# A fused attention and mixture-of-experts kernel: one shared-expert tile, three weight splits, the row list and the last loads put elsewhere in the order

## Chip, cores and metric

The kernel runs on one core of a Trainium2 chip. The metric is the time of one execution on the device, in microseconds. The program text is a set of hand-ordered instruction streams, one for each engine, that meet through semaphores.

## What is computed

The reference takes 1024 tokens (4 x 256) of width 256. It first adds a gated attention block with 8-bit projections, then a gated mixture-of-experts block, the part that this case is about:

```python
x = x + tanh(g_xattn) * xattn(layernorm(x), ctx, ...)
# then, with xf = layernorm(x), T = 1024 tokens, H = 256
scores  = sigmoid(xf @ w_router)                  # 8 experts
top_vals, top_idx = top_k(scores, 2)              # two experts for each token
combine = scatter(top_vals / sum(top_vals))
out     = sum_e combine[:, e] * ((silu(xf @ w1[e]) * (xf @ w3[e])) @ w2[e])    # F = 176
shared  = (silu(xf @ ws1) * (xf @ ws3)) @ ws2                                  # FS = 352
x = x + tanh(g_ffn) * (out + shared)
```

## The kernel before, in words

**Attention** takes the first 444 us or so: 32 items (4 batches x 8 groups), each of some 11 us, and TensorE is busy nearly all of the time. It is not touched.

**Split numbers.** A float32 factor is kept as a high part (float16) and a tail (bfloat16), and a product is three matmuls (`split3`). The expert weights lie in HBM in 12 chunks of 1024 columns. SyncE loads chunk q into the ring buffer q % 4 once chunk q - 4 has been split (L310 to L318). ScalarE copies the high parts (`weight_heads`, into `whi`) and VectorE subtracts the tails (`weight_tails`, into `wlo`). Chunks 0 to 2 hold the shared expert, and expert e ends in chunk 3, 4, 5, 6, 8, 9, 10, 11 for e = 0 to 7. Chunks 0 to 4 are split during the last attention items, chunk 5 on its own, and chunk AHEAD + b in turn b of the block loop.

**The shared expert** is worked in two halves h of 512 tokens and three tiles j of its 352 hidden columns. k = 3h + j counts them. `up(h, j, par)` makes two products of 6 matmuls of 512 columns each into two PSUM banks, ScalarE takes silu of the first (`silu_out`), VectorE multiplies (`hidden`, into `hfull`), ScalarE and VectorE split the result (`hidden_heads`, `hidden_tails`), and `down(h, j, par)` adds 12 matmuls of 256 columns into banks 6 and 7. `sums_out(h)` then adds banks 6 and 7 to the residual `x_sb`.

**Routing.** VectorE ranks the tokens for each expert (`slots`). TensorE turns the ranks into a list of rows by 16 small matmuls, `block_rows` writes that list (`row_at`), and `weight_map` writes where in `whi` the weights of each block lie (`weight_at`). TensorE reads that address into a register (`address(b)`).

**23 blocks of 128 rows.** GpSimd fetches the rows of all 23 blocks by indirect DMA (`fetch_rows`, L1691), one after another, and only then sends the 23 results (`send_sums`, L1696), also one after another, each when ScalarE has copied the block's result out of PSUM (`block_out`). For block b TensorE does `block_transposes`, `block_up`, `hidden_transposes` and `block_down`, and each stage goes through ScalarE and VectorE (`block_heads`, `block_tails`, `block_silu`, `block_hidden`, `block_hidden_heads`, `block_hidden_tails`). Loop turn b holds: up of b, hidden transposes of b - 1, down of b - 2, row transposes of b + 2.

**The end.** When all results are in HBM, SyncE loads them back, 8 loads of 256 KB, two for each quarter of the tokens: quarter q lands in `y_in[q]`. Quarters 0 and 1 are added to `x_sb` on VectorE (`expert_sums`, L1594, with the routing shares as factors). Quarters 2 and 3 are added on TensorE, as products with diagonal matrices of the shares, into banks 6 and 7, where the shared half 1 is summed too. Then `sums_out(1)` adds both banks, and four stores of 256 KB (L340) write the output, in the order of the quarters.

The order that the change touches is, on TensorE, L652 to L731; on ScalarE, L956 to L1007; on VectorE, L1514 to L1605; on SyncE, L332.

Of the kernel before, what the change touches and what calls it, by code (L numbers as in the profile page):

```python
# [27 lines left out]
B, S, H = 4, 256, 256  # L28
# [17 lines left out]
ST = (FS + P - 1) // P  # L46
# [5 lines left out]
BLOCKS = 23  # L52
WHOLE = 1.5 * 2.0 ** 23
MID = (B - 1) * S // P
HALVED = 3
AHEAD = 6

V_IN, V_LNW, V_LNB, V_AFF, V_SMOOTH = 0, 8, 10, 12, 20
NV = V_SMOOTH + 4 * G
# [2 lines left out]
def build(nc, x, ctxT, wall, wp, vecs, scal, wr, ffn, consts, places, tri, lanes, rows_hbm, sums_hbm, out):  # L62
    with ExitStack() as ctx:
# [141 lines left out]
        def bank(n, cols=512, first=0, rows=P):  # L205
            return ps[0:rows, n, first:first + cols]
# [12 lines left out]
        s = {n: sem(n) for n in names}  # L219
# [46 lines left out]
        def experts_ready(eng, b):  # L266

            q = (EBASE + (min(b, E - 1) + 1) * EW - 1) // SLOT
            heads_done(eng, q)
            tails_done(eng, q)  # L270
# [7 lines left out]
        def _(sp):  # L278
# [50 lines left out]
            heads_done(sp, CHUNKS - 1)  # L329
            tails_done(sp, CHUNKS - 1)  # L330
            y_rows = sums_hbm.rearrange("(k n p) d -> p k n d", p=P, k=2)
            for n in range(4):  # L332
                for k in range(2):
                    sp.dma_start(y_in[n][:, k], y_rows[:, k, 2 * n:2 * n + 2, :]).then_inc(ld_y[n], 16)
            for n in range(4):
# [10 lines left out]
        def _(pe):  # L346
            def mm(o, lhsT, rhs, start, stop, **k):
                return nc.tensor.matmul(o, lhsT, rhs, start=start, stop=stop, **k)  # L348
# [265 lines left out]
            def down(h, j, par):  # L614

                k = h * ST + j
                pe.wait_ge(s["f_hlo"], k + 1)
                wc = slice(j * UW + 2 * H, j * UW + 3 * H)
                for t in range(4):
                    o = bank(6 + t // 2, H, (t % 2) * H)  # L620
                    hh, hl = hhi[par][:, t * P:(t + 1) * P], hlo[par][:, t * P:(t + 1) * P]

                    mm(o, hh, whi[:, wc], j == 0 and t % 2 == 0, False, skip_group_check=True)
                    mm(o, hh, wlo[:, wc], False, False, skip_group_check=True)
                    last = mm(o, hl, whi[:, wc], False, j == ST - 1, skip_group_check=True)
                last.then_inc(s["f_down"], 1)
# [28 lines left out]
                for k in range(2):  # L655
                    last = mm(bank(5, BLOCKS), in_lane[:, k, n, :], in_block[:, k, n, :], n == 0 and k == 0, n == NT - 1 and k == 1)
            last.then_inc(s["f_rank"], 1)
            pe.wait_ge(s["f_map"], 1)
            at_reg = {}

            def address(b):
                at_reg[b] = pe.value_load(weight_at[0:1, b:b + 1], min_val=EBASE, max_val=EBASE + (E - 1) * EW)

            address(0)
            down(0, 1, 1)
            down(0, 2, 0)

            def block_transposes(b):

                pe.wait_ge(ld_row[b % 8], 16 * (b // 8 + 1))  # L670
                wait(pe, "g_xlo", b - 1)
                for c in range(C):
                    last = nc.tensor.transpose(bank(b % 2, P, c * P), xg[b][:, c * P:(c + 1) * P], ident)  # L673
                last.then_inc(s["g_xT"], 1)

            def block_up(b):

                if b < E:
                    experts_ready(pe, b)
                pe.wait_ge(s["g_xlo"], b + 1)  # L680
                wait(pe, "g_h", b - 1)
                for c in range(C):
                    wc = bass.ds(at_reg[b] + c * 2 * F, 2 * F)
                    last = split3(bank(2 + b % 2, 2 * F), xhi[b % 2][:, c * P:(c + 1) * P], xlo[b % 2][:, c * P:(c + 1) * P], whi[:, wc], wlo[:, wc], c == 0, c == C - 1)
                last.then_inc(s["g_up"], 1)
# [18 lines left out]
                last.then_inc(s["g_dn"], 1)  # L704

            block_transposes(0)
            block_transposes(1)
            for b in range(BLOCKS + 2):
                if b < BLOCKS:
                    block_up(b)  # L710
                if b + 1 < BLOCKS:
                    address(b + 1)
                if 1 <= b <= BLOCKS:
                    hidden_transposes(b - 1)
                if b >= 2:
                    block_down(b - 2)
                if b + 2 < BLOCKS:
                    block_transposes(b + 2)
            pe.wait_ge(s["g_y"], BLOCKS)
            up(1, 0, 1)  # L720
            up(1, 1, 0)
            down(1, 0, 1)
            up(1, 2, 1)
            down(1, 1, 0)
            pe.wait_ge(s["f_diag"], 8)
            for n in range(4):
                if n % 2 == 0:
                    pe.wait_ge(ld_y[2 + n // 2], 32)
                for k in range(2):
                    mm(bank(6 + n // 2, H, (n % 2) * H), diag[:, n, k, :], y_in[2 + n // 2][:, k, n % 2, :], False, False, skip_group_check=True)  # L730
            down(1, 2, 1)  # L731


        @block.scalar
        def _(act):
# [224 lines left out]
            scores_out(1, MID, NT)  # L960
            silu_out(2, 0)
            weight_heads(5)
            hidden_heads(1, 1)
            hidden_heads(2, 0)

            def block_heads(b):

# [20 lines left out]

            block_heads(0)
            block_heads(1)  # L990
            for b in range(BLOCKS + 2):
                if b < BLOCKS:
                    block_silu(b)
                if 1 <= b <= BLOCKS:
                    block_hidden_heads(b - 1)
                if b >= 2:
                    block_out(b - 2)
                if b + 2 < BLOCKS:
                    block_heads(b + 2)
                if AHEAD + b < CHUNKS:  # L1000
                    weight_heads(AHEAD + b)
            silu_out(3, 1)
            silu_out(4, 0)
            hidden_heads(3, 1)
            hidden_heads(4, 0)
            silu_out(5, 1)
            hidden_heads(5, 1)  # L1007
# [3 lines left out]
        def _(dve):  # L1011
# [475 lines left out]

            def hidden(k, par):

                wait(dve, "f_hhi", k - 1)  # L1490
                dve.wait_ge(s["f_h3"], k + 1)
                dve.wait_ge(s["f_silu"], k + 1)
                V.tensor_tensor(hfull[par], bank(UP_BANK[par][1]), silu[par], ALU.mult).then_inc(s["f_h"], 1)
# [27 lines left out]
            route_first(1, late_)  # L1521
            route_second(1, late_)
            slots(late_)
            weight_map()
            block_rows()
            hidden(1, 1)
            hidden(2, 0)
            hidden_tails(1, 1)
            hidden_tails(2, 0)

            def block_tails(b):

# [14 lines left out]
                V.tensor_tensor(hTlo[b % 2], bank(4 + b % 2, H), hThi[b % 2], ALU.subtract).then_inc(s["g_hlo"], 1)  # L1547

            def sums_out(h):
                dve.wait_ge(s["f_down"], (h + 1) * ST)  # L1550
                for r in range(2):
                    v = x_sb[:, (2 * h + r) * 512:(2 * h + r + 1) * 512]
                    V.scalar_tensor_tensor(v, bank(6 + r), gate[:, 1:2], v, ALU.mult, ALU.add).then_inc(s["f_sum"], 1)

# [10 lines left out]
                V.tensor_scalar(diag[:, n, k, :], ident, shares[:, k, 4 + n:5 + n], None, ALU.mult).then_inc(s["f_diag"], 1)  # L1565

            block_tails(0)
            block_tails(1)
            sums_out(0)
            weight_tails(5)  # L1570
            for b in range(BLOCKS + 2):
                if b < BLOCKS:
                    block_hidden(b)
# [20 lines left out]
                        ins = V.scalar_tensor_tensor(v, y_in[q][:, k, n, :], gates[:, k, 2 * q + n:2 * q + n + 1], v, ALU.mult, ALU.add)  # L1594
                        ins.then_inc(s["f_add"], 1)

            hidden(3, 1)
            hidden_tails(3, 1)
            hidden(4, 0)
            hidden_tails(4, 0)  # L1600
            expert_sums(0)
            hidden(5, 1)
            hidden_tails(5, 1)
            expert_sums(1)
            sums_out(1)  # L1605


# [157 lines left out]
```

## Time and profile before

| | us |
|---|---|
| median of 3 runs | 553.28 (552.95 to 554.07) |
| the profiled execution | 553.36 |
| its span | 551.5 |
| TensorE matmul busy | 494.6 (90%) |
| VectorE busy | 449.5 (81%) |
| ScalarE busy | 382.6 (69%) |
| GpSimd busy | 297.9 (54%) |
| HBM read and written | 25.46 MB, 6.16 MB |

The span is what the profile's rows cover. The profiled execution took 1.86 us more than its span. Times in rows are microseconds from the start of the span. A line number in a row is that of the instruction's text, so a helper's line stands for all that call it: L348 is every plain matmul, L737 every ScalarE copy. Some times in the span help in reading: attention ends at about 454, the row list is written at 469, the block loop begins at 477.6 and its last product ends at 530.2, the loads of the results are issued from 534.7, and the last store from 548.9.

### The profile page before, as it was taken

The numbers are of one execution on the slowest core, as the hardware profiler recorded it, in microseconds if no ns is written. First come the engines' busy times: TensorE is split into PE (matmuls) and PEld (weight loads), VectorE is DVE, ScalarE is ACT, GpSimd is POOL, SyncE is SP. The second block draws the span as 40 slices with busy tenths as digits, with TensorE's granted clock in tenths as the row PEclk, the third lists the DMA queues.
The fourth block names the chain that finished last, engine by engine and source line by source line (L and its number), as shares of the span: only waits on it lengthen the run. The fifth ranks groups of instructions, "written<-read, shape, count | busy, mean of one in ns | idle before, by whom it ended". The sixth has DMA issues, their size and how long they took to land.

```text
span 551.5 us, 12596 instructions
## 1 busy us (share of the span) xinstructions
PE 494.6 (90%) x4344; PEld 397.2 (72%) x4349; DVE 449.5 (81%) x1010; ACT 382.6 (69%) x1055; POOL 297.9 (54%) x345
## 2 busy tenths in 40 slices
PE   3978557799999999999999999999999985789986
PEld 3856556578888888888888788888888753467754
DVE  5976877788888888888889899989999978686634
ACT  1547776678778877887788777888888764376641
POOL 1111025566756675667566757776677520787740
PEclk9989796899999999999999999999999999799999
DMA  7734852310000000000000000000110421354225
GB/s 268 203 103 119 262 172 82 92 40 2 2 2 3 0 2 2 2 2 1 2 2 1 2 1 1 2 2 1 41 40 8 147 77 40 97 175 98 85 69 187
DMA packets 16561, 33.61 MB, mean 61 GB/s; under 512 B 2958, under 2 KB 9618, under 8 KB 16499
## 3 DMA queue, kind: packets, MB, share of 16 engines
q1 hardware_dynamic: 14290, 27.69, 16.6%
q0 software_dynamic: 2208, 5.12, 3.3%
q8 instruction: 36, 0.59, 0.5%
q14 instruction: 27, 0.21, 0.1%
HBM read 25.46 MB, written 6.16 MB: 57 GB/s over the span
## 4 chain that ended last, share of the span: by engine, by line
PE 75%; DVE 10%; DMA 3%; ACT 3%; issue 3%; SPq 2%; POOL 2%; DVEq 0%; POOLq 0%; ACTq 0%
PE ps L348 59%; PE ps L449 7%; PE ps L500 5%; PE ps L506 2%; DMA ring<-in_wall 2%; PE ps L692 1%; DVE wlo L1064 1%; DMA ring<-sums 1%; POOL rstd L1627 1%; SPq L302 1%; SPq L301 1%; PE ps L673 1%; DVE plo L1324 1%; DVE late L1384 1%; DVE negmax L1173 1%
## 5 line engine op out<-in xcount | busy, mean ns | idle before, releaser
L1642 POOL TENSOR_SCALAR late<-late,rinv 128x256 f32<-128x256 f32 x128 | 71.1, 568 | 88.9 <-DVE rinv L1181 88.9
L348 PE MATMUL ps<-whi,xq 128*128 128x128 f16 (+1 forms) x512 | 92.2, 247 | 1.8 <-DVE wlo L1064 1.1
L348 PE MATMUL ps<-wlo,xq 128*128 128x128 bf16 (+1 forms) x512 | 89.0, 247 | 0.0
L1633 POOL TENSOR_TENSOR qklo<-q,late 128x512 bf16<-128x512 f32 x64 | 74.2, 1159 | 17.3 <-DVE late L1161 17.3
L834 ACT ACTIVATE late<-ps,negmax 128x256 f32<-128x256 f32 x128 | 59.6, 471 | 33.9 <-DVE negmax L1173 33.9
L1627 POOL TENSOR_TENSOR rstd<-var,mhalf 128x10 f32<-128x10 f32 x32 | 64.1, 2004 | 27.5 <-DVE var L1144 27.5
L737 ACT ACTIVATE q<-ps,aff 128x512 f32<-128x512 f32 (+2 forms) x98 | 71.4, 730 | 9.2 <-PE ps L449 5.0
L348 PE MATMUL ps<-late,vuse 128*128 128x256 f32 x256 | 69.4, 398 | 1.0 <-ACT late L737 1.0
L449 PE MATMUL ps<-cst,xn 128*128 128x128 f32 x320 | 53.5, 284 | 9.7 <-DVE xn L1152 5.1
L348 PE MATMUL ps<-phi,catq 128*128 128x256 f16 x256 | 57.7, 273 | 1.2 <-DVE catq L1215 1.2
L348 PE MATMUL ps<-plo,catq 128*128 128x256 bf16 x256 | 57.6, 273 | 0.0
L348 PEld LDWEIGHTS ps<-late,vuse 128*128 128x128 f32 x256 | 44.9, 194 | 16.4 <-ACT late L737 11.4
L348 PEld LDWEIGHTS ps<-whi,xq 128*128 128x128 f16 x512 | 50.4, 99 | 6.1 <-issue 1.7
L348 PEld LDWEIGHTS ps<-wlo,xq 128*128 128x128 f16 x512 | 50.4, 98 | 3.8
L1140 DVE TENSOR_REDUCE var<-sq 128x10 f32<-128x1280 f32 x32 | 47.5, 1485 | 6.8 <-ACT sq L811 6.8
L348 PE MATMUL ps<-cst,ring 128*128 128x128 f32 x256 | 34.6, 300 | 15.3 <-DMA ring<-in_wall 15.3
L737 ACT ACTIVATE late<-ps 128x512 f32<-128x512 f32 (+1 forms) x72 | 43.3, 603 | 6.7 <-PE ps L348 6.4
L737 ACT ACTIVATE late<-ps,sm 128x256 bf16<-128x256 f32 x64 | 26.9, 471 | 29.7 <-PE ps L348 29.7
L348 PEld LDWEIGHTS ps<-cst,ring 128*128 128x128 f32 x256 | 34.0, 216 | 16.1 <-issue 9.5
L348 PE MATMUL ps<-whi,plo 128*128 x184 | 43.2, 293 | 2.3 <-issue 1.2
L1173 DVE TENSOR_REDUCE negmax<-ps 128x2 f32<-128x512 f32 x64 | 43.4, 679 | 0.6 <-PE ps L348 0.6
L449 PEld LDWEIGHTS ps<-cst,xn 128*128 128x128 f32 x320 | 34.4, 144 | 12.1 <-DVE xn L1152 5.2
(205 smaller groups left out, 1335.4 us busy)
## 6 DMA issues: line engine op xcount, KB each, us to landing
ring<-in_wall SPq DMA_DIRECT2D x16, 512.0 KB, 3.8
ring<-in_ffn SPq DMA_DIRECT2D x11, 512.0 KB, 3.8
ring<-in_wp SPq DMA_DIRECT2D x8, 512.0 KB, 4.4
ring<-sums SPq DMA_DIRECT2D x8, 256.0 KB, 4.7
rows<-stage SPq DMA_DIRECT2D x2, 768.0 KB
x_sb<-in_x SPq DMA_DIRECT2D x1, 1024.0 KB, 5.5
vxhi<-phi SPq DMA_DIRECT2D x8, 128.0 KB, 2.3
vxlo<-plo SPq DMA_DIRECT2D x8, 128.0 KB, 2.4
```

Of the source, the lines that this page charges most:

```text
L301: sp.dma_start(vxhi[to, b * G * D:(b + 1) * G * D], vshi[rows, b // 2, :]).then_inc(s["ld_vx"], 16)
L348: return nc.tensor.matmul(o, lhsT, rhs, start=start, stop=stop, **k)
L449: last = nc.tensor.transpose(bank(bk, P, h * S + t * P), xn[:, par, blk * D:(blk + 1) * D], ident)
L500: last = nc.tensor.transpose(bank(3 + h, P, tc * S + t * P), prob[:, (2 * h + t) * S + tc * P:(2 * h + t) * S + (tc + 1) * P], ident)
L506: last = nc.tensor.transpose(bank(6, P, h * P), probx[:, 2 * h * SC:(2 * h + 2) * SC], ident)
L737: return nc.scalar.activation(o, i, ACT.Identity, **k)
L834: last = nc.scalar.activation(prob[:, n * S:(n + 1) * S], bank(3 + h, S, (n % 2) * S), ACT.Exp, bias=negmax[:, n:n + 1], accum_out=rsum[:, ...
L1140: V.tensor_reduce(var[:, :], flat_sq[:, :].rearrange("p (g d) -> p g d", d=D), AX, ALU.add).then_inc(s["red_done"], 1)
L1173: V.tensor_reduce(negmax[:, 2 * h:2 * h + 2], bank(3 + h).rearrange("p (t s) -> p t s", t=2), AX, ALU.max, negate=True).then_inc(s["max_do ...
L1627: PL.tensor_tensor(rstd[:, :], var[:, :], mhalf[:, :], ALU.pow).then_inc(s["pow_done"], 1)
L1633: PL.tensor_tensor(qklo[:, cols], q32[:, cols], qk[:, cols], ALU.subtract).then_inc(s["qlo_done"], 1)
L1642: last = PL.tensor_scalar(prob[:, cols], prob[:, cols], rinv[:, n:n + 1], 1.0, ALU.mult, ALU.mult)
```

## The change

TensorE does `up(1, 0, 1)`, the first tile of the second shared half, before `down(0, 1, 1)`, and not after the blocks. `block_transposes(0)` and the reading of the first weight address come between the two remaining downs. Block 1's up waits for `hidden(3, 1)`, which reads the same banks. After the blocks `up(1, 1, 0)` waits for the last block's hidden values alone, not for its results. The products with the diagonals are cut in two: quarter 2 before the last down, quarter 3 after it, with a count of its own, and `sums_out(1)` waits for each bank by itself. SyncE loads the quarters in the order 2, 3, 0, 1. VectorE writes the row list ahead of the weight map, splits chunks 5, 6 and 7 ahead of the block loop (in before chunk 5), and adds quarter 0 after the last shared tile's tails. ScalarE's order follows.

```diff
--- before.py
+++ after.py
@@ -53,7 +53,7 @@
 WHOLE = 1.5 * 2.0 ** 23
 MID = (B - 1) * S // P
 HALVED = 3
-AHEAD = 6
+AHEAD = 8
 
 V_IN, V_LNW, V_LNB, V_AFF, V_SMOOTH = 0, 8, 10, 12, 20
 NV = V_SMOOTH + 4 * G
@@ -329,7 +329,7 @@
             heads_done(sp, CHUNKS - 1)
             tails_done(sp, CHUNKS - 1)
             y_rows = sums_hbm.rearrange("(k n p) d -> p k n d", p=P, k=2)
-            for n in range(4):
+            for n in (2, 3, 0, 1):
                 for k in range(2):
                     sp.dma_start(y_in[n][:, k], y_rows[:, k, 2 * n:2 * n + 2, :]).then_inc(ld_y[n], 16)
             for n in range(4):
@@ -655,15 +655,13 @@
                 for k in range(2):
                     last = mm(bank(5, BLOCKS), in_lane[:, k, n, :], in_block[:, k, n, :], n == 0 and k == 0, n == NT - 1 and k == 1)
             last.then_inc(s["f_rank"], 1)
-            pe.wait_ge(s["f_map"], 1)
             at_reg = {}
 
             def address(b):
                 at_reg[b] = pe.value_load(weight_at[0:1, b:b + 1], min_val=EBASE, max_val=EBASE + (E - 1) * EW)
 
-            address(0)
+            up(1, 0, 1)
             down(0, 1, 1)
-            down(0, 2, 0)
 
             def block_transposes(b):
 
@@ -677,6 +675,8 @@
 
                 if b < E:
                     experts_ready(pe, b)
+                if b == 1:
+                    pe.wait_ge(s["f_h"], ST + 1)
                 pe.wait_ge(s["g_xlo"], b + 1)
                 wait(pe, "g_h", b - 1)
                 for c in range(C):
@@ -704,6 +704,9 @@
                 last.then_inc(s["g_dn"], 1)
 
             block_transposes(0)
+            pe.wait_ge(s["f_map"], 1)
+            address(0)
+            down(0, 2, 0)
             block_transposes(1)
             for b in range(BLOCKS + 2):
                 if b < BLOCKS:
@@ -716,19 +719,25 @@
                     block_down(b - 2)
                 if b + 2 < BLOCKS:
                     block_transposes(b + 2)
+            pe.wait_ge(s["g_h"], BLOCKS)
+            up(1, 1, 0)
             pe.wait_ge(s["g_y"], BLOCKS)
-            up(1, 0, 1)
-            up(1, 1, 0)
             down(1, 0, 1)
             up(1, 2, 1)
             down(1, 1, 0)
             pe.wait_ge(s["f_diag"], 8)
-            for n in range(4):
-                if n % 2 == 0:
-                    pe.wait_ge(ld_y[2 + n // 2], 32)
-                for k in range(2):
-                    mm(bank(6 + n // 2, H, (n % 2) * H), diag[:, n, k, :], y_in[2 + n // 2][:, k, n % 2, :], False, False, skip_group_check=True)
+
+            def share_products(q):
+
+                pe.wait_ge(ld_y[q], 32)
+                for n in range(2 * q - 4, 2 * q - 2):
+                    for k in range(2):
+                        last = mm(bank(4 + q, H, (n % 2) * H), diag[:, n, k, :], y_in[q][:, k, n % 2, :], False, q == 3 and k == 1, skip_group_check=True)
+                return last
+
+            share_products(2)
             down(1, 2, 1)
+            share_products(3).then_inc(s["f_down"], 1)
 
 
         @block.scalar
@@ -960,8 +969,11 @@
             scores_out(1, MID, NT)
             silu_out(2, 0)
             weight_heads(5)
+            weight_heads(6)
             hidden_heads(1, 1)
             hidden_heads(2, 0)
+            weight_heads(7)
+            silu_out(3, 1)
 
             def block_heads(b):
 
@@ -988,6 +1000,7 @@
 
             block_heads(0)
             block_heads(1)
+            hidden_heads(3, 1)
             for b in range(BLOCKS + 2):
                 if b < BLOCKS:
                     block_silu(b)
@@ -999,9 +1012,7 @@
                     block_heads(b + 2)
                 if AHEAD + b < CHUNKS:
                     weight_heads(AHEAD + b)
-            silu_out(3, 1)
             silu_out(4, 0)
-            hidden_heads(3, 1)
             hidden_heads(4, 0)
             silu_out(5, 1)
             hidden_heads(5, 1)
@@ -1487,7 +1498,7 @@
 
             def hidden(k, par):
 
-                wait(dve, "f_hhi", k - 1)
+                wait(dve, "f_hlo", k - 1)
                 dve.wait_ge(s["f_h3"], k + 1)
                 dve.wait_ge(s["f_silu"], k + 1)
                 V.tensor_tensor(hfull[par], bank(UP_BANK[par][1]), silu[par], ALU.mult).then_inc(s["f_h"], 1)
@@ -1521,12 +1532,15 @@
             route_first(1, late_)
             route_second(1, late_)
             slots(late_)
+            hidden(1, 1)
+            block_rows()
             weight_map()
-            block_rows()
-            hidden(1, 1)
             hidden(2, 0)
             hidden_tails(1, 1)
             hidden_tails(2, 0)
+            weight_tails(5)
+            weight_tails(6)
+            hidden(3, 1)
 
             def block_tails(b):
 
@@ -1547,8 +1561,8 @@
                 V.tensor_tensor(hTlo[b % 2], bank(4 + b % 2, H), hThi[b % 2], ALU.subtract).then_inc(s["g_hlo"], 1)
 
             def sums_out(h):
-                dve.wait_ge(s["f_down"], (h + 1) * ST)
                 for r in range(2):
+                    dve.wait_ge(s["f_down"], (h + 1) * ST + h * r)
                     v = x_sb[:, (2 * h + r) * 512:(2 * h + r + 1) * 512]
                     V.scalar_tensor_tensor(v, bank(6 + r), gate[:, 1:2], v, ALU.mult, ALU.add).then_inc(s["f_sum"], 1)
 
@@ -1565,9 +1579,10 @@
                 V.tensor_scalar(diag[:, n, k, :], ident, shares[:, k, 4 + n:5 + n], None, ALU.mult).then_inc(s["f_diag"], 1)
 
             block_tails(0)
+            weight_tails(7)
             block_tails(1)
             sums_out(0)
-            weight_tails(5)
+            hidden_tails(3, 1)
             for b in range(BLOCKS + 2):
                 if b < BLOCKS:
                     block_hidden(b)
@@ -1594,13 +1609,11 @@
                         ins = V.scalar_tensor_tensor(v, y_in[q][:, k, n, :], gates[:, k, 2 * q + n:2 * q + n + 1], v, ALU.mult, ALU.add)
                         ins.then_inc(s["f_add"], 1)
 
-            hidden(3, 1)
-            hidden_tails(3, 1)
             hidden(4, 0)
             hidden_tails(4, 0)
-            expert_sums(0)
             hidden(5, 1)
             hidden_tails(5, 1)
+            expert_sums(0)
             expert_sums(1)
             sums_out(1)
```

## Rows read from the trace of the kernel before

**Rows 1.** Chain of waits that ended last: start, duration, what; 470 to 478, then the end.
```profile
471.32 4.89 PE ps L348 x24
...
531.75 2.81 DMA sums<-plo,xn
...
537.15 5.15 DMA ring<-sums
```

**Rows 2.** Timeline of GpSimd: start, duration, line, operation, and idle time with its releaser.
```profile
469.58 1.22 POOL L1691 DMA_INDIRECT phi<-rows,xn  x1 [12.45 <-DVE xn L1486]
...
487.47 1.90 POOL L1691 DMA_INDIRECT phi<-rows,xn  x1 [0.30 <-issue]
489.67 0.94 POOL L1691 DMA_INDIRECT phi<-rows,xn  x1 [0.30 <-issue]
...
527.41 0.98 POOL L1696 DMA_INDIRECT sums<-plo,xn  x1 [1.13 <-ACT plo L737]
529.18 0.98 POOL L1696 DMA_INDIRECT sums<-plo,xn  x1 [0.79 <-ACT plo L737]
```

**Rows 3.** Timeline of VectorE around the start of the blocks.
```profile
469.11 0.17 DVE L1486 TENSOR_SCALAR xn<-ps 128x23 uint32<-128x23 f32 x1
...
476.88 0.75 DVE L1534 TENSOR_TENSOR plo<-ps,plo 128x256 bf16<-128x256 f32 x2 [4.96 <-ACT plo L737]
...
487.32 1.23 DVE L1319 TENSOR_TENSOR wlo<-ring,whi 128x1024 bf16<-128x1024 f32 x1 [0.16 <-ACT whi L737]
```

**Rows 4.** Timeline of ScalarE just before the blocks.
```profile
476.46 0.66 ACT L737 ACTIVATE plo<-ps 128x256 f16<-128x256 f32 x2 [5.27 <-PE ps L673]
```

**Rows 5.** Timeline of TensorE: row list, shared downs, hidden transposes L692 of blocks 0, 6, 20.
```profile
468.22 0.56 PE L348 MATMUL ps<-xn,late 128*128 128x23 f16 x16 [2.10 <-DVEq L1475]
471.32 0.40 PE L348 MATMUL ps<-whi,kxlo 128*128 128x256 f16 x1 [2.53 <-DVE kxlo L1498]
...
480.39 0.44 PE L692 MATMUL ps<-cst,sq 128*128 128x128 f32 x2 [0.37 <-DVE sq L1542]
...
486.44 0.32 PE L348 MATMUL ps<-whi,plo 128*128 x1 [0.58 <-issue]
...
495.13 0.41 PE L692 MATMUL ps<-cst,sq 128*128 128x128 f32 x2
...
525.15 0.41 PE L692 MATMUL ps<-cst,sq 128*128 128x128 f32 x2
```

**Rows 6.** Engines' busy time by stretch; granted TensorE clock after POOL, then DMA share, GB/s.
```profile
468.00:470.00 2.00, 0.56 (x16) 0.47 (x16) 1.79 (x7) 0.09 (x1) 0.42 (x1) 0.71 0.00 0
475.50:476.50 1.00, 1.00 (x10) 0.81 (x8) 0.00 (x0) 0.04 (x1) 0.70 (x2) 0.92 0.26 90
35.33:38.74 3.41, 3.19 (x11) 1.75 (x11) 1.80 (x5) 1.21 (x1) 0.00 (x0) 0.50 0.03 11
...
530.65:535.85 5.20, 5.15 (x23) 2.27 (x24) 0.69 (x1) 1.64 (x3) 1.78 (x2) 1.00 0.06 8
```

**Rows 7.** DMA issues at 535.11, 537.15, 538.17 and a fetch at 482.92: KB, us to landing.
```profile
ring<-sums SPq DMA_DIRECT2D x1, 256.0 KB, 3.0
...
ring<-sums SPq DMA_DIRECT2D x1, 256.0 KB, 5.1
...
ring<-sums SPq DMA_DIRECT2D x1, 256.0 KB, 5.5
...
phi<-rows,xn POOLq DMA_INDIRECT x1, 6.1
```

**Rows 8.** Timeline of the end, and the landing of a store (last row, DMA view).
```profile
542.43 3.69 PE L348 MATMUL ps<-ring,late 128*128 128x256 f32 x16 [0.35 <-DMA ring<-sums]
542.93 1.79 DVE L1594 SCALAR_TENSOR_TENSOR x_sb<-ring,xn,x_sb 128x256 f32<-128x256 f32 x4
...
547.47 1.41 DVE L1553 SCALAR_TENSOR_TENSOR x_sb<-ps,gate,x_sb 128x512 f32<-128x512 f32 x2 [2.76 <-PE ps L348]
...
out<-x_sb SPq DMA_DIRECT2D x2, 256.0 KB, 2.2
```

## The prediction, made before the changed kernel ran

> **What bounds the kernel now.** I read the chain of waits from its end first, then the engines' timelines where it passes, then the clock by stretches, and last the DMA landings. The end of the program is a relay. The last send of results starts on GpSimd at 531.75 and lands 2.81 us later; SyncE then issues eight loads, the sixth, at 537.15, lands at 542.3 and completes quarter 2 [rows 1]. TensorE starts the diagonal products at 542.43, they and the last down end at 547.45, and `sums_out(1)` fills 547.47 to 548.88 [rows 8]. The span ends 2.62 us after that.
>
> What sets 531.75? GpSimd works one unbroken queue from 469.58: 23 fetches, one each 1.25 us when undisturbed, then 23 sends at 1.29 us. It waits for a block's result only twice beyond its usual 0.30 us, by 0.83 and 0.49 us [rows 2]. So blocks that end earlier can bring the last send forward by only 0.83 + 0.49 = 1.32 us. After that the queue itself is the bound.
>
> Some fetches take longer. The one at 487.47 took 1.90 us and its neighbour 0.94 [rows 2]; it began inside a weight split on VectorE that ran from 487.32 to 488.55 [rows 3], and ended 0.82 us after it. All five long fetches after 481 (1.41, 1.74, 1.90, 1.48, 1.50 us) show this pattern and cost 3.3 us in all, for seven splits. So a split costs the queue 0 to 0.95 us, 0.47 on average. The Trainium skill's page "SBUF — State Buffer", section "SBUF: two separate sides", says that a VectorE operation with two SBUF inputs shuts GpSimd out of a shared port pair for its whole length; by that rule the delay ends with the split, as this trace shows.
>
> The stretch ahead of the blocks: TensorE ends the row list at 468.78, idles 2.53 us for the hidden tails, and works two downs in 4.89 us at half clock [rows 5, 1]. The granted clock fell to half at about 468.8 (0.71 over 468 to 470) and was full again from about 475.6 [rows 6].
>
> **Part 1, up(1, 0, 1) into the gap.** 24 matmuls of 512 columns took 5.20 us at full clock [rows 6], so this tile takes 2.6 us, or 5.2 at half clock. It can start at about 469.05, when `hidden(1, 1)` (0.69 us, now first behind `slots`, so 468.25 to 468.95) is done. The work ahead of 468.8 is unchanged, so I let the clock fall there again. For its return there are two bounds: 3.4 us after the fall, as in 35.33 to 38.74 where TensorE was almost always busy, or 4.3 us after work begins, as from 471.32 to 475.6 [rows 5, 6]. That gives 472.2 to 473.4, and the up ends at 473.2 to 473.9. Two downs of 1.3 us at full clock and four transposes (0.6 with the address read, whose cost the trace doesn't show apart; 0 to 0.5, I take 0.2) bring block 0's up to 476.8 to 477.5, where it was 477.56. The moved tile is paid for by idle time and clock.
>
> **Part 2, VectorE ahead of the blocks.** It sat idle for 4.96 us before 476.88 [rows 3], ScalarE for 5.27 before 476.46 [rows 4]. Into that go the splits of chunks 5 and 6 (1.21 each) and `hidden(3, 1)` (0.69), then behind block 0's tails chunk 7 (1.21), block 1's tails (0.41), `sums_out(0)` (1.40) and `hidden_tails(3, 1)` (0.69). Queued behind all these is `block_hidden(0)`, for which TensorE's first hidden transpose waits, at 480.39 in before [rows 5]. Adding up: 472.15 for the second hidden tails, 474.5 after two splits, 475.2, block 0's tails to 475.8, 477.0, block 1's tails to 477.4, sums 478.8, tails 479.45, block hidden 479.75: 0.6 earlier than before; with the slower clock return 480.5. I take 0.3 earlier (bounds -0.7, nothing hidden, to +0.7). The new wait of block 1's up for `hidden(3, 1)` (475.2) costs nothing in either case. The three ScalarE copies (1.05 each) lie in its idle time.
>
> **Part 3, chunks two turns earlier.** From block 0 to block 6 the hidden transposes lie 14.74 us apart for six blocks; from 6 to 20, 30.02 for fourteen, 2.14 each [rows 5]. So the first six lose 1.9 us. Two TensorE stalls of 0.58 and 0.60 (at 486.44, where block 4 needs chunk 8, and 491.78, chunk 10) are part of it [rows 5]. With AHEAD at 8 chunk 8 is split in turn 0 and chunk 11 in turn 3. Splits beside blocks 4 and 5 are gone, and the intervals 3.04, 3.02, 2.28 and 2.21 become some 2.1, 2.15, 2.28, 2.15: 1.9 us gained (bounds 1.2, the two stalls, and 2.2). Loads 9, 10 and 11 are issued from about 473.4, 474.6 and 477 and no longer from 480.2. They now cross the fetches of rows 2 to 6. A fetch in such a crossing landed after 6.1 us rather than 2.7 to 3.0 [rows 7]. Row 3, issued at about 474.7, would then land at 480.8, beside its transposes at about 480: 0 to 0.8 us, I take 0, as the load that crosses it is one, where three crossed that row.
>
> Blocks thus end 0.3 + 1.9 = 2.2 us earlier (bounds 0.5 and 2.9).
>
> **Part 4, the row list.** `block_rows` moves from 469.11 [rows 3] to about 468.98: 0.12 us off GpSimd's start. GpSimd's side: 1.32 + 0.12, less one more hidden tails (0.69, two SBUF inputs) that a fetch may meet: 0 to 0.55, I take 0.2. That is 1.2 us. It is less than the blocks' 2.2, so **the last send comes 1.2 us earlier**. One bound is how often the seven splits are met: by the spread of their five hits and two misses I allow 1 us each way.
>
> **Part 5, the end.** Loads land by position: second at 538.1, sixth at 542.3, eighth at 543.7 [rows 7]. All move by 1.2, and the first store (256 KB, formerly amid the loads) now comes behind them, 0 to 0.7 us, I take 0.35. Quarter 2 then lands at 536.9, quarter 0 at 540.75, quarter 1 at 542.1. TensorE ends its blocks at 527.9 and needs 2.6 + 1.4 + 2.6 + 1.4 = 8.0 us until the diagonals: 535.9. Then half of 3.69, a down of 1.4, and the other half [rows 8] from 536.9: 542.0. VectorE: quarter 0 in 1.79 from 540.75, quarter 1 in 1.79 to 544.35, `sums_out(1)` 1.41: 545.75 in place of 548.88, 3.1 us earlier. So of the 5.0 us of TensorE on the path only 1.9 goes: `expert_sums` take its place. Three stores now follow one another at 0.7 to 0.75 us instead of two, each landing in 2.2 us when two are out [rows 8]: 0 to 0.7 us more, I take 0.3. Sum: 2.8 us. The span becomes 548.7 and the time 553.36 - 2.8 = 550.6; the profiled run lies 0.08 above the median, so **550.5**.
>
> **Rivals.** (a) The blocks' whole gain arrives: splits miss the fetches, and the last send comes 2.2 us or more earlier. Then 549.5 and down to 548.3. For it: a fetch that starts just ahead of a split is not delayed. (b) The front gives nothing or the queue meets all splits, shift 0: 553.36 - 1.6 = 551.8. For it: two splits now stand back to back. (c) No change to measure: shift 0, and VectorE's 3.6 us of expert sums wait for late landings while the stores crowd (0.7), so that the change doesn't shorten the end as its new order suggests: 552.5 to 553.5. (d) Slower: back-to-back splits hold one fetch over both, and every split is met in full. Seven at 0.95, 1.2 for the pair and 0.55 for the tails are 8.4 us on the queue in place of 3.3, which moves the last send 3.7 us back: 553.36 + 3.7 - 1.6 = 555.4. It turns the sign once the delays pass about 6.3 us in all, and the measured sign at 7.4. Against it: two of seven splits met none, and the mean was half a split. The page on SBUF named above speaks against the change here: by its rule each split placed where fetches run is a lockout.
>
> A clock that falls while TensorE waits for quarter 2 would double 5.1 us of work at the end, to 547.1: it then decides over VectorE by 1.4 us and would leave 551.9, inside (b).
>
> **How the numbers follow.** About 0.2% (1.1 us) is what this kernel's measurement can tell from no change, so faster means under 552.2. Forecast (549.7 to 551.4) 0.50, (a) 0.17, (b) 0.18, (c) 0.10, (d) 0.05. The first three are faster: 0.85. The range that leaves out some 2 in 10 runs from 548.8 to 552.2: below it a part of (a), above it (c) and (d).
>
> **What would show it.** Block 0's hidden transposes near 480.1; six intervals of about 12.9 us; GpSimd with no wait over 0.30 between its first fetch and its last send, which starts near 530.5; its long fetches now between 472 and 487; the last wait of `sums_out(1)` on VectorE's own sums and not on TensorE; the last store issued near 545.8. I am wrong if GpSimd still waits for ScalarE, if its fetches sum to over 1 us more or less, or if quarters 0 and 1 land later than 541 and 542.5.

## The result, and the profile after

Over four runs the changed kernel took 548.71 us (547.19 to 549.87) and the kernel before 553.67 us. The ratio is 0.9904, 95% interval 0.9881 to 0.9927, so some 5 us faster. The forecast was 550.5 with a range of 548.8 to 552.2: right in sign, and the time lies just below the range. A second set (e1 below) gave a ratio of 0.9918 (0.9897 to 0.9940).

The profiled execution took 549.87 us, its span is 548.1, and it is the slowest of its four. Part of the scatter has nothing to do with the change. In the fourteen profiles of this study the row list's matmuls begin anywhere between 465.7 and 469.0, although TensorE and VectorE do the same work in the same order before them. So I count every profile from there: from the list's matmuls to the end of the span the kernel before takes 83.28 and 83.38 us (two profiles), the changed kernel 79.13 and 78.83. The gain so counted is 4.35 us.

TensorE's timeline, the lines that answer to [rows 5]: the row list, the moved tile, the first wait for a fetched row, and the hidden transposes of blocks 0 and 6.

```profile
468.97 0.56 PE L348 MATMUL ps<-xn,late 128*128 128x23 f16 x16 [2.10 <-DVEq L1486]
469.91 1.01 PE L348 MATMUL ps<-xq,whi 128*128 128x512 f16 x2 [0.38 <-DVE kxhi L1504]
...
478.45 0.44 PE L671 MATMUL ps<-cst,phi 128*128 128x128 f32 x2 [0.36 <-DMA phi<-rows,xn]
...
480.29 0.44 PE L692 MATMUL ps<-cst,sq 128*128 128x128 f32 x2 [0.47 <-DVE sq L1556]
...
493.30 0.41 PE L692 MATMUL ps<-cst,sq 128*128 128x128 f32 x2
```

The wait of 2.53 us in [rows 5] is gone. Block 0's hidden transposes come 11.32 us after the list's matmuls (12.17 before), and the six blocks up to block 6 then take 13.01 us (14.74 before).

The clock over three stretches, the column after POOL:

```profile
468.00:469.93 1.93, 0.58 (x17) 0.52 (x18) 1.68 (x6) 0.13 (x1) 0.00 (x0) 0.89 0.00 0
469.93:472.90 2.97, 2.97 (x8) 1.02 (x9) 2.74 (x7) 1.98 (x3) 2.30 (x2) 0.50 0.16 44
472.90:474.00 1.10, 1.10 (x7) 0.51 (x6) 1.10 (x2) 0.58 (x2) 0.94 (x1) 0.99 0.36 108
```

It fell at about 469.5 and came back at 472.9, 3.4 us later, the nearer of the two bounds.

GpSimd's timeline, to be read against [rows 2]: the first three fetches, three later ones, the first send and the last.

```profile
470.16 1.22 POOL L1704 DMA_INDIRECT phi<-rows,xn  x1 [12.27 <-DVE xn L1497]
471.68 1.08 POOL L1704 DMA_INDIRECT phi<-rows,xn  x1 [0.30 <-issue]
473.06 1.67 POOL L1704 DMA_INDIRECT phi<-rows,xn  x1 [0.30 <-issue]
...
481.30 1.23 POOL L1704 DMA_INDIRECT phi<-rows,xn  x1 [0.31 <-issue]
482.83 1.73 POOL L1704 DMA_INDIRECT phi<-rows,xn  x1 [0.31 <-issue]
...
487.40 1.47 POOL L1704 DMA_INDIRECT phi<-rows,xn  x1 [0.30 <-issue]
...
501.68 1.02 POOL L1709 DMA_INDIRECT sums<-phi,xn  x1 [0.30 <-ACT phi L746]
...
530.09 0.98 POOL L1709 DMA_INDIRECT sums<-plo,xn  x1 [0.31 <-issue]
```

No send waits beyond 0.31 us. The queue is unbroken from 470.16 to 530.09. VectorE's splits, beside which the third fetch grew long:

```profile
472.69 2.35 DVE L1330 TENSOR_TENSOR wlo<-ring,whi 128x1024 bf16<-128x1024 f32 x2
...
476.46 1.21 DVE L1330 TENSOR_TENSOR wlo<-ring,whi 128x1024 bf16<-128x1024 f32 x1
```

The fetch of 473.06 ends at 474.73, 0.82 us after the first of the two (which itself ends at 473.91): it was held over one, not over both. In every profile but those of e7 and e8 (below), a fetch that begins inside a split, at least 0.07 us after its start and at least 0.12 us before its end, ends 0.81 to 0.83 us after that split. It takes from 0.95 to 1.97 us by then. The fetch of 476.29 begins 0.17 us ahead of the split of 476.46 and takes 0.94 us, as if alone.

The end, in the timelines of TensorE, VectorE and SyncE (compare [rows 8]):

```profile
536.15 1.89 PE L348 MATMUL ps<-ring,late 128*128 128x256 f32 x8
...
539.19 1.89 PE L348 MATMUL ps<-ring,late 128*128 128x256 f32 x8
...
540.43 3.51 DVE L1609 SCALAR_TENSOR_TENSOR x_sb<-ring,xn,x_sb 128x256 f32<-128x256 f32 x8 [3.19 <-DMA ring<-sums]
...
542.26 3.40 SPq L340 DMA_DIRECT2D out<-x_sb  x4
543.86 1.41 DVE L1567 SCALAR_TENSOR_TENSOR x_sb<-ps,gate,x_sb 128x512 f32<-128x512 f32 x2
```

TensorE has not a gap from 528.35 to 541.08. VectorE waits 3.19 us for quarter 0 (`y_in[0]`, in the row as `ring`) and is then the bound: its sums end at 545.27.

Where the 4.35 us lie, in us, by means of the two profiles of each kernel:

| stretch | before | after | gain |
|---|---|---|---|
| row list's matmuls to first fetch | 1.36 | 1.19 | 0.17 |
| first fetch to first send | 32.43 | 31.50 | 0.93 |
| first send to last send | 29.79 | 28.43 | 1.36 |
| last send to first load | 2.92 | 2.20 | 0.72 |
| first load to end of VectorE's sums | 14.18 | 12.85 | 1.33 |
| from there to the end of the span | 2.65 | 2.82 | -0.17 |

### The profile page after: what moved, and what is told of

The parts are those of the page before. It is cut to its first block, busy times and chain, and to the rows that moved or that the text cites. A ratio compares the mean times of both kernels' runs of the same rounds, so it can differ in the third digit from the quotient of the medians.

```text
span 548.1 us, 12603 instructions
## 1 busy us (share of the span) xinstructions
PE 494.7 (90%) x4349; PEld 397.3 (72%) x4349; DVE 449.8 (82%) x1010; ACT 382.6 (70%) x1055; POOL 296.8 (54%) x345
## 4 chain that ended last, share of the span: by engine, by line
PE 70%; DVE 11%; issue 5%; POOL 4%; DMA 4%; ACT 3%; SPq 2%; POOLq 0%; DVEq 0%; ACTq 0%
PE ps L348 55%; PE ps L449 7%; PE ps L500 5%; POOL sums L1709 3%; PE ps L506 2%; DMA ring<-in_wall 2%; DMA ring<-sums 1%; DVE wlo L1075 1%; POOL rstd L1640 1%; SPq L302 1%; SPq L301 1%; PE ps L692 1%; DVE plo L1335 1%; DVE late L1395 1%; ACT phi L746 1%
## 5 line engine op out<-in xcount | busy, mean ns | idle before, releaser
L348 PE MATMUL ps<-whi,xq 128*128 128x128 f16 (+1 forms) x512 | 93.7, 250 | 1.9 <-DVE wlo L1075 1.1
L348 PE MATMUL ps<-wlo,xq 128*128 128x128 bf16 (+1 forms) x512 | 90.4, 250 | 0.0
L819 ACT ACTIVATE sq<-ps 128x1024 f32<-128x1024 f32 x32 | 32.8, 1025 | 14.2 <-PE ps L348 14.2
```

The source lines that it names most:

```text
L819: nc.scalar.activation(flat_sq[:, 0:8 * D], ps[:, base:base + 2, :].rearrange("p a b -> p (a b)"), ACT.Square, scale=D ** -0.5)
```

## The experiments

Times of different sets of runs are compared through the kernel before, as ratios; "counted from the list" is the span less the start of the list's matmuls.

**e1, the changed kernel again.**

> The changed kernel once more, as the yardstick for the others of this call. The first profile of it holds three gains against the kernel before, counted from the row-list matmuls: the GpSimd queue 2.4 us, the landing of the last send 0.7 us, the end behind the loads 1.2 us, less 0.2 for the stores. If all of this is the change's own, the ratio to before is 0.992 (4.2 us) again and the last send lands after some 2.1 us; if the landing of the last send only differs from run to run, it may be 2.8 us here and the gain 3.5 us.

548.30 us, ratio 0.9918. The last send again took 2.2 us to the first load. Each stretch of the table repeats within 0.3 us, the long fetches to 0.1 us (1.67, 1.22, 1.74, 1.38). One more fetch took 1.03 us where it took 0.96. How fetches meet splits is thus in the main a property of the order, not chance.

**e2, the old end on the new front.** Left out below: `sums_out(1)` waits for both banks at once again, and quarter 0 is added ahead of the last shared tile.

```diff
-            for n in (2, 3, 0, 1):
+            for n in range(4):
...
             share_products(2)
+            share_products(3).then_inc(s["f_down"], 1)
             down(1, 2, 1)
-            share_products(3).then_inc(s["f_down"], 1)
```

> The changed kernel with the old end alone: quarters loaded in the order 0, 1, 2, 3, both diagonal products in one piece ahead of the last down, sums_out(1) waiting for both banks at once, quarter 0 added ahead of the last shared tile. My theory: the end is worth 1.2 to 1.9 us, so this is that much slower than the changed kernel, with TensorE's diagonal products back on the path behind quarter 2. Rival (the expert sums on VectorE take the whole place of the diagonal products): no difference.

551.77 us, ratio 0.9975 (0.9957 to 0.9992): 3.5 us slower than the changed kernel in the same set of runs (4.0 counted from the list), twice what I expected. TensorE's timeline says why.

```profile
540.33 6.14 PE L348 MATMUL ps<-ring,late 128*128 128x256 f32 x16 [3.97 <-DMA ring<-sums]
```

The same 16 matmuls took 3.69 us in [rows 8]. With a tile less behind the blocks TensorE ran dry for 3.97 us, and the granted clock was half of full when quarter 2 landed:

```profile
538.00:540.30 2.30, 0.00 (x0) 0.00 (x1) 1.54 (x4) 0.63 (x1) 0.00 (x0) 0.60 1.04 359
540.30:542.00 1.70, 1.67 (x4) 1.42 (x5) 1.14 (x3) 0.00 (x0) 0.00 (x0) 0.50 0.42 143
542.00:544.00 2.00, 2.00 (x6) 1.53 (x6) 0.00 (x0) 0.00 (x0) 0.00 (x0) 0.50 0.38 131
```

**e5, the same with the wait filled.** This tells the clock apart from the loads and adds that run beside the products.

```diff
             down(1, 1, 0)
+            for n in range(16):
+                mm(bank(0), whi[:, 0:P], mhi[:, 0, 0:512], True, True)
             pe.wait_ge(s["f_diag"], 8)
```

> As e2_end_old (old end on the new front), with 16 more matmuls of 512 columns into an unused PSUM bank between the shared half's second down and the diagonal products, 3.5 us at full clock, where TensorE sat idle for 3.97 us. In e2 the 16 diagonal matmuls then took 6.14 us where the kernel before has 3.69. My theory now: the idle wait let TensorE's clock fall and that is 2.4 us of what the old end costs; with the wait filled they take 3.7 us again and this kernel is some 2 us faster than e2, about 549.5 us, although it does more work. Rival (the diagonal products were slowed by the loads or by the VectorE adds beside them): they stay at 6 us and the time stays at that of e2.

550.78 us, ratio 0.9944 against 0.9975: 1.7 us faster than e2 with 16 matmuls more. Counted from the list 80.93 against 82.97.

```profile
539.10 3.69 PE L348 MATMUL ps<-ring,late 128*128 128x256 f32 x16 [0.97 <-DMA ring<-sums]
```

The intervals of e2 and e5 just overlap, so it is the rows that decide: the same 16 matmuls, with the loads and adds beside them, took 3.69 and not 6.14 us. The clock was thus 1.7 to 2.4 us of what the old end costs on the new front. The other 2.0 us (80.93 against 78.98) are the order of the end itself, about what I had expected of it. The Trainium skill's page "TensorE: Matmul & The Clock Gate", section "Part 1: The HAM clock gate (the "warmup" mystery)", says that activity is what releases the throttle; the trace agrees here: with the wait filled the granted clock is 1.00 from 534 to the last product, and without it 0.50 from 540.3 to 544.

**e6, the new end on the old front** (with the new place of the row list): `up(1, 0, 1)` and its ScalarE and VectorE parts behind the blocks, AHEAD at 6, splits at their old places.

> The kernel before with the new end and the new place of the row list alone: the first shared tile of half 1 stays behind the blocks, and AHEAD is 6 with the splits at their old places. My theory: TensorE ends its last block at 530 and needs 5.2 + 1.4 + 2.6 + 1.4 us to the first diagonal product, so the new end brings 0.7 us at most, 552.3 to 553 us: the new end needs the earlier front. Rival (the parts simply add, and the end's part is the 3.5 us that undoing it cost): 549.5 us.

551.99 us, ratio 0.9968 (0.9953 to 0.9982): 1.8 us faster than before. Counted from the list 81.83, 1.5 less than before; the row list gives 0.17, the landing of the last send 0.73 and the stretch from the first load to the end of the sums 0.94, and the sends and stores take 0.4 back. I had expected 0.7 us at most, so that missed too: the end does bring something of its own, and I had no term for the landing. The rival (3.5 us) falls: the parts don't add. Undoing the end costs 3.5 us on the new front, doing it brings 1.8 on the old.

**e3, splits late.**

```diff
-AHEAD = 8
+AHEAD = 6
...
-            weight_tails(5)
-            weight_tails(6)
...
-            weight_tails(7)
...
+            weight_tails(5)
```

> The changed kernel with AHEAD at 6 and the splits of chunks 5, 6 and 7 at their old places. My theory: the first six block intervals grow from 12.9 back to some 14.7 us, GpSimd waits for ScalarE again near its last sends, and the last send comes 1.0 to 1.5 us later than in the changed kernel. Rival (the blocks were never the bound, only the queue's own length counts): no difference, apart from how many fetches meet a split.

551.98 us, ratio 0.9986 (0.9970 to 1.0002), 3.7 us slower than the changed kernel, and 2.9 counted from the list. The six blocks take 14.74 us again, and GpSimd waits again:

```profile
479.71 1.43 POOL L1700 DMA_INDIRECT phi<-rows,xn  x1 [0.30 <-issue]
...
527.88 0.98 POOL L1705 DMA_INDIRECT sums<-plo,xn  x1 [1.17 <-ACT plo L746]
529.65 0.99 POOL L1705 DMA_INDIRECT sums<-plo,xn  x1 [0.79 <-ACT plo L746]
```

The last send comes 3.0 us later than in the changed kernel: 1.45 in the fetches (six meet a split, against four) and 1.6 in the sends. I had priced only the second. So half of what the splits' place brings works through GpSimd's fetches. With e2's 3.5 us it is one of the two large parts of the change; the two overlap, as both together are more than the whole gain.

**e4, the tile late.** In this run `up(1, 0, 1)` and all that hangs on it stand behind the blocks again.

> The changed kernel with up(1, 0, 1) and all that hangs on it back behind the blocks. My theory: the gap ahead of the blocks was paid by idle time and the queue sets the last send, so the front is not faster or slower by more than 0.3 us; at the end TensorE needs 2.6 us more from 528.4 on, ending at about 543.7 where VectorE's expert sums end at 543.9, so 0 to 0.6 us slower in all. Rival (the moved tile is the gain): 2.6 us slower than the changed kernel.

549.28 us, ratio 0.9941 (0.9922 to 0.9959), 1.0 us slower than the changed kernel, and 0.5 counted from the list. The intervals of the two overlap, and the count from the list lies within the 0 to 0.6 us that I expected. Its front is even faster in itself (block 0's hidden transposes 10.88 us after the list, against 11.32 and 11.41), but one more fetch meets a split (1.70 us), and the last send comes 0.85 later. The rival's 2.6 us falls: the tile brings little. In e2 its absence from the end even left the wait in which TensorE's clock fell.

**e7, splits without length.** The kernel leaves out the low parts of the weights of chunks 5 to 11, all but 8 columns of each.

```diff
+                if q > 4:
+                    cols = slice(cols.start, cols.start + 8)
```

> The changed kernel with the VectorE tails of chunks 5 to 11 cut to 8 columns each (left out: the low parts of these expert weights). My theory: with no long VectorE operation of two SBUF inputs beside them, all 23 fetches take 0.95 us on GpSimd, the queue from first fetch to first send shrinks from 31.5 to about 29.5 us, and the last send comes up to 2 us earlier or until the blocks hold it. Rival (the long fetches come from the DMA rings that the weight loads fill): the long ones stay, for the loads are the same.

```profile
466.87 1.22 POOL L1706 DMA_INDIRECT phi<-rows,xn  x1 [12.28 <-DVE xn L1499]
...
520.14 0.98 POOL L1711 DMA_INDIRECT sums<-plo,xn  x1 [1.16 <-ACT plo L746]
522.24 0.98 POOL L1711 DMA_INDIRECT sums<-plo,xn  x1 [1.11 <-ACT plo L746]
```

The first fetch takes 1.22 us in all fourteen profiles, and the second meets the shared hidden tails (1.08). Behind them every fetch took 0.94 or 0.95 us, with the weight loads as before: the long fetches come from VectorE's splits and not from full DMA rings. First fetch to first send fell from 31.5 to 29.16 us. Yet the last send came only 0.2 us earlier, counted from the list, and the time (547.29 us, ratio 0.9899, 0.9876 to 0.9923) can't be told from the changed kernel's. The 2.3 us reappear as waits of the sends for ScalarE. In the changed kernel the queue and the blocks thus reach the last send within 0.2 us of each other.

**e8, one SBUF input.** The kernel leaves out the subtraction of the high part, so its results are wrong and only its times are of use.

```diff
+                    V.tensor_scalar(wlo[:, cols], ring[:, q % RING, 0:cols.stop - cols.start], rs8[:, 0:1], rs8[:, 1:2], ALU.subtract, ALU.mult)
```

> The changed kernel with the VectorE tails of chunks 5 to 11 replaced by a tensor_scalar of the same 1024 columns, with one SBUF input and per-partition scalars (left out: the high part is not subtracted, so these low parts are wrong). If only operations with two SBUF inputs hold GpSimd back, the fetches all take 0.95 us although VectorE is busy about as long; if any busy VectorE does, the delays stay, 2.4 us in all as in the changed kernel.

The operation took 0.8 us and not 1.21, so it was not "as long". Both simple outcomes fail: first fetch to first send took 30.0 us, between e7's 29.16 and the changed kernel's 31.5. The rows tell more than the sum. Each operation of VectorE below is followed by the fetch that began inside it.

```profile
476.55 0.80 DVE L1331 TENSOR_SCALAR wlo<-ring,rs 128x1024 bf16<-128x1024 f32 x1
477.02 1.14 POOL L1707 DMA_INDIRECT phi<-rows,xn  x1 [0.30 <-issue]
...
479.39 0.68 DVE L1512 TENSOR_TENSOR kxlo<-kxhi,kxlo 128x512 bf16<-128x512 f32 x1
479.72 1.17 POOL L1707 DMA_INDIRECT phi<-rows,xn  x1 [0.30 <-issue]
...
484.90 0.85 DVE L1331 TENSOR_SCALAR wlo<-ring,rs 128x1024 bf16<-128x1024 f32 x1 [0.52 <-ACT whi L746]
485.03 0.94 POOL L1707 DMA_INDIRECT phi<-rows,xn  x1 [0.30 <-issue]
```

The first fetch ends 0.81 us after the one-input operation, as others do after a split with two inputs. So do two more, of 1.28 and 1.02 us (0.84 and 0.81 us after it). The fetch of 1.17 us met the shared hidden tails, which have two SBUF inputs in every run. Two fetches, those of 482.52 and 485.03, began 0.03 and 0.12 us into a one-input operation and weren't held at all. A split with two inputs held one that began 0.07 us into it, so that it took 1.97 us (486.19 in e9 below). One-input operations of this form thus hold a fetch too, until they end. Part of the smaller toll is their shorter time; why the two early fetches went free stays open. The time was 548.03 us, ratio 0.9896 (0.9872 to 0.9921).

**e9, the kernel before again**, a single execution.

> A second profile of the kernel before. In its first profile the last send (start to the first load) took 2.93 us, where it took 2.2 us in each kernel run since. If that is the change's own, it is 2.9 here too; my theory is that it differs by chance from run to run, so 2.2 us. The fetches should again lose some 3.3 us to splits, with two waits for ScalarE near the last sends, and the row list's matmuls may start anywhere from 465.5 to 469 us, as they did in the runs so far.

552.21 us. The list's matmuls began at 467.02, long fetches of 1.41, 1.73, 1.97, 1.44 and 1.55 us, and again 2.92 us from the last send to the first load. I had expected chance; with 2.92 and 2.93 us in its two profiles and 2.19 to 2.21 in the twelve others it is not. In the DMA view of those microseconds the kernel before has two instruction loads beside the send, in both profiles (these rows are e9's):

```profile
q0 software_dynamic: 96, 0.00, 2.2%
q8 instruction: 1, 0.02, 2.0%
q14 instruction: 1, 0.01, 1.0%
...
sums<-plo,xn POOLq DMA_INDIRECT x1, 2.8
```

and the changed kernel has none:

```profile
q0 software_dynamic: 99, 0.00, 3.0%
...
sums<-plo,xn POOLq DMA_INDIRECT x1, 2.1
```

All ten other kernels landed it in 2.1 us too. The packet times of the traces show how. The landing of a send shows there as 16 counts of a semaphore, and the loads wait for the last. In the changed kernel all 16 of the last send come 1.91 to 2.08 us after its start. In the kernel before 14 come by 2.09, and two at 2.74 and 2.81 (e9: 2.68 and 2.80). The instruction load on q8, one packet of 16 KB, runs from 0.63 to 1.55 us after the send's start, and the one on q14, 8 KB, from 1.42 to 1.83. Packets of the sends that are late begin as these end, the last ones at 1.83 (e9: q14 ends at 1.90, and they begin at 1.90). e6 had a packet on q14 too, but it ended at 1.35, ahead of the send's last packets at 1.58, and all 16 counts came by 2.07. So a small part of the last send stood behind an instruction load. No run moved that load alone, and what moved it out of the way is open: e2, e3, e4 and e6 each take back one part of the change and still land the send in 2.1 us.

**e10 to e12, a shorter end.** The first puts VectorE's sum of bank 6 into its 3.19 us of waiting. The second loads in the order 2, 0, 3, 1. The third also adds the first half of quarter 1 while the second is in flight. In all three the stores go out in the order in which the sums become ready.

```diff
+            sums_out(1, (0,))
             expert_sums(0)
             expert_sums(1)
-            sums_out(1)
+            sums_out(1, (1,))
```

> The changed kernel with VectorE's sums_out of bank 6 put ahead of the expert sums, in the 3 us in which VectorE waits for quarter 0, and the stores in the order 2, 0, 1, 3. My theory: VectorE's adds behind quarter 0 (3.5 + 1.4 us, back to back in the changed kernel) are the bound of the end, so this saves the 0.7 us of one bank. Rival (the stores, or TensorE's last products, are the bound): no difference.

546.75 us, ratio 0.9882 (0.9863 to 0.9900); counted from the list 77.89, 1.1 less than the mean of the two profiles of the changed kernel. The last sum is 0.75 us of VectorE and no longer 1.41:

```profile
537.66 0.75 DVE L1567 SCALAR_TENSOR_TENSOR x_sb<-ps,gate,x_sb 128x512 f32<-128x512 f32 x1 [2.16 <-PE ps L348]
538.33 3.50 DVE L1609 SCALAR_TENSOR_TENSOR x_sb<-ring,xn,x_sb 128x256 f32<-128x256 f32 x8
541.74 0.75 DVE L1567 SCALAR_TENSOR_TENSOR x_sb<-ps,gate,x_sb 128x512 f32<-128x512 f32 x1
```

> The changed kernel with the loads in the order 2, 0, 3, 1, VectorE's order quarter 0, bank 6, quarter 1, bank 7, and the stores in the order 0, 2, 1, 3. Quarter 0 then lands about 7 us after the first load is issued and not 8.1, TensorE waits about 1 us for quarter 3. My theory: 1.0 us less than the changed kernel. Rival (the last landing or TensorE's last products decide): 0.3 us or less.

547.56 us, ratio 0.9885 (0.9863 to 0.9906); from the list 77.53, 1.45 less than the changed kernel.

> As e11_loads_2031, with a semaphore of its own for the second half of quarter 1, so that VectorE adds the first half while the second is still in flight. My theory: 1.2 us less than the changed kernel, as VectorE no longer waits between quarter 0 and quarter 1. Rival: as e11.

546.38 us, ratio 0.9870 (0.9850 to 0.9890), the lowest median of the study; from the list 77.83, 1.15 less, so that by this count it brings nothing beyond e11. Against the kernel before all three are clear of no change; among themselves, and mostly against the changed kernel too, the intervals of the times overlap, and what supports them is the count from the list. The rivals (0 to 0.3 us) don't fit it.

## Why the prediction was right or wrong

**What bounds it: right.** The relay from GpSimd's queue to the last store was the chain, and it still is. The 1.32 us of waits between sends went wholly (1.36).

**Part 1, the gap: right in kind.** Clock fall and return came as in the nearer bound, and block 0 was 0.8 us earlier where I took 0.3. "The moved tile is paid for by idle time and clock" holds only in part: without the tile (e4) block 0 came another 0.5 us earlier. e4 also shows that the tile is worth little in all.

**Part 3, chunks earlier: right for the blocks.** Six intervals of 13.01 us against 12.9 forecast, no TensorE stall for a chunk, blocks 2.4 us earlier against 2.2. The crossing of loads and rows cost one wait of 0.36 us, where I took 0.

**Part 4, the queue: here it failed.** The step reads "1.32 + 0.12, less one more hidden tails [...] 0.2. That is 1.2 us." It left the splits' toll on the fetches at 3.3 us, an average of 0.47 for each of seven, with 1 us each way. The fetches gained 0.93 us instead of losing 0.2: four of seven splits were met, for 2.3 us. e7 shows that the splits are what the toll comes from, and e1 that it repeats. Nor is it an average: in the kernel before, too, all five long fetches end 0.82 us after their split, so the toll follows from where the fetch begins in it. I treated a fixed timing as a draw. With this term at its measured size the queue comes 2.4 us earlier, no more than the blocks' measured 2.4, and the sum is 1.1 us larger, 549.4, inside the range.

**A term that was missing.** From the last send to the first load I carried 2.92 us over unchanged. It became 2.20: 0.7 us, and the two instruction loads that held two of its 16 counts no longer fall there.

**Part 5, the end: the mechanism right, a size off.** VectorE's sums took the place of TensorE's products, as forecast. But I credited 0.35 us for the store that no longer runs amid the loads. Quarter 0 landed 8.1 us after the first load was issued (7.9 in e1), where the sixth load took 7.6 us before; nothing was given back. The stretch gained 1.33 us and not 1.9.

**The rivals.** (a) is nearest, and the measured time lies in its band (549.5 down to 548.3), to which I gave 0.17: the last send came 2.5 us earlier relative to the list. Its condition, splits that miss the fetches, came true for three of seven. (b) and (c) fell. (d), both splits holding one fetch, did not occur: the fetch was held over the first alone.

**The range** was built from terms within one execution and left out the scatter ahead of the list, some 3 us over the profiles, which goes straight into every time. Put together, the measured terms (last send 2.46, landing 0.72, end 1.33, less 0.17 at the stores) give 4.35 us where I had 2.8, and 553.28 - 4.35 = 548.9. The last 0.2 us down to the measured 548.71 is within the scatter, so that falling just outside the range rather than just inside it is luck; the gain that was too small is not.

## What to carry to other kernels

When two chains end at the same point, read how close the second is before pricing a gain in the first: here a 2.3 us relief of the queue (e7) moved the last send by 0.2 us. An operation moved on VectorE changes which GpSimd transfers it holds up; lay the new timeline beside the queue's fixed cadence (1.25 us from fetch to fetch here) and read the meetings off, rather than take an average. And an engine that waits at the end may need its work there: moving a tile away left TensorE idle and its clock at half, so that the old end cost 3.5 us on the new front, some 2 of them for the clock.

## What was not expected of the hardware

One-input VectorE operations of 0.8 us also held up GpSimd's fetches, to 1.14 and 1.28 us against 0.95, and these ended 0.81 and 0.84 us after the operation. `sums_out(0)`, which takes one of its two inputs from PSUM, did not: the fetch of 478.66 in the kernel before began 0.44 us into one of its operations, took 0.95 us and ended 0.65 us after it. Identical work took from 465.7 to 469.0 us to reach the same point in fourteen profiles. And the landing of the last indirect DMA had two values, 2.8 us in both profiles of the kernel before and 2.1 in all others: two of its 16 counts came 0.7 us late where an instruction load of 16 KB and one of 8 KB ran beside it.
